# Loop order of the projection and the split of chunk 3's normalisation in a fused layer kernel

## What was changed

In the high part of the projection, from chunk 2 on, the outer loop goes over the output halves h and the inner one over the input halves d; for chunks 0 and 1 it stays the other way round. Chunk 3 joins the split normalisation: ACT normalises tiles 0 and 1 (`normalise_first`), DVE tiles 2 and 3 (`normalise_rest`, right behind `x_low` of chunk 2), and PE transposes that chunk tile by tile. Chunks 4 to 7 stay with ACT, with the count that PE waits for lowered by one.

```diff
@@ ACT, first_phase(k)
                 x_high(k + 1)
-                if k + 2 < CHUNKS:
+                if k + 2 == FIRST:
+                    normalise_first(k + 2, k % 2)
+                elif k + 2 < CHUNKS:
                     normalise(k + 2, k % 2)
                 if k < LATER:
                     take_ffn(k)
@@ DVE, first_phase(k, j)
                 to_filter_layout(k, 1)
                 if more >= 1:
                     x_low(k + 1)
+                if k + 2 == FIRST:
+                    normalise_rest(k + 2, j)
@@ PE
             def transposes(k, j):
-                pe.wait_ge(xn_done, k - FIRST + 1)
+                pe.wait_ge(xn_done, k - FIRST)
...
             def project_high(k, halves=range(KH)):
-                for d in range(KH):
-                    pe.wait_ge(hi_done[d], k + 1)
-                    for h in halves:
+                for a in range(KH):
+                    for c in halves:
+                        h, d = (a, c) if k >= 2 else (c, a)
+                        if h == halves[0]:
+                            pe.wait_ge(hi_done[d], k + 1)
                         if d == 0:
                             pe.wait_ge(p_done[h], k)
                         mm(pT_ps[h][:, :], W1h[:, d, h * P:(h + 1) * P], hi[buf[k]][d][:, :], start=(d == 0), stop=False)
...
             for k in range(2, CHUNKS - 1):
                 project(k)
-                transposes(k + 1, (k + 1) % 2)
+                if k + 1 == FIRST:
+                    first_transposes(k + 1, (k + 1) % 2)
+                else:
+                    transposes(k + 1, (k + 1) % 2)
                 if k < LATER:
                     feed_forward(k)
```

## The computation

```python
# x: (2, 2048, 256) float32; W1, W2, w: 256x256; memory_weights: 41x256
xn = layernorm(x)                                  # over the last axis, eps 1e-5
p  = xn @ W1 + bias1                               # the projection
p  = fsmn_memory(p, memory_weights)                # per channel: 40 taps along time, plus
                                                   # memory_weights[0] * (total - band_sum)
attn = p @ W2 + bias2
ffn  = xn @ (ternary(w) * alpha).T + ffn_bias
out  = x + attn + ffn
```

## Baseline

| what | value |
|---|---|
| time, median of 3 runs | 106.13 us (106.1 to 106.27) |
| time of the profiled execution | 106.17 us |
| its span in the trace | 104.4 us |
| PE busy | 98.0 us (94%) |
| DVE busy | 87.3 us (84%) |
| ACT busy | 66.8 us (64%) |
| POOL busy | 61.6 us (59%) |
| chain that ended last, by engine | PE 74%, DVE 10%, DMA 4%, ACT 4%, POOL 2% |

### One profiled run, no edit

One profiled execution on the slowest core, in us unless ns is written; L12 is line 12 of the kernel. 1 busy time (PEld: TensorE's weight loads), 2 busy tenths in 40 slices (PEclk: granted clock), 3 DMA queues, 4 the chain that ended last, 5 costly groups with the idle time before them and its releaser, 6 DMA issues.

```text
span 104.4 us, 3269 instructions
## 1 busy us (share of the span) xinstructions
PE 98.0 (94%) x1302; PEld 91.0 (87%) x1302; DVE 87.3 (84%) x181; ACT 66.8 (64%) x140; POOL 61.6 (59%) x104
## 2 busy tenths in 40 slices
PE   6947999999999999999999999999999999999980
PEld 6934779797788989898989999999999999999970
DVE  0659999899999989782956899999977999998960
ACT  5157249745979798888744044447988899995000
POOL 7925755568988988678792700000445489999100
DMA  2899811299998609993000000000000005376895
GB/s 53 259 352 251 225 39 30 55 361 312 275 154 126 103 6 162 168 140 77 0 0 6 0 6 6 0 6 6 0 6 6 0 0 193 133 255 223 269 340 203
DMA packets 29394, 12.55 MB, mean 120 GB/s; under 512 B 19440, under 2 KB 29380, under 8 KB 29380
## 3 DMA queue, kind: packets, MB, share of 16 engines
q1 hardware_dynamic: 29380, 12.35, 46.1%
HBM read 8.02 MB, written 4.33 MB: 118 GB/s over the span
## 4 chain that ended last, share of the span: by engine, by line
PE 74%; DVE 10%; DMA 4%; ACT 4%; POOL 2%; issue 2%; SPq 1%; POOLq 0%
PE xT_ps L783 10%; PE y_ps L783 10%; PE o_ps L712 6%; PE o_ps L713 6%; PE pT_ps L688 5%; PE pT_ps L696 4%; PE pT_ps L689 4%; PE xT_ps L678 4%; DMA W<-in_L_attn_W_dram 4%; DVE stats L469 3%; PE pT_ps L796 2%; PE pT_ps L804 2%; PE pT_ps L798 2%; PE o_ps L798 2%; PE xT_ps L798 2%
## 5 line engine op out<-in xcount | busy, mean ns | idle before, releaser
L305 POOL TENSOR_TENSOR lo<-p,hi 128x512 fp32r<-128x512 f32 x14 | 18.2, 1324 | 19.5 <-ACT hi L440 19.4
L299 POOL TENSOR_TENSOR x<-x,ffn 128x512 f32<-128x512 f32 x16 | 20.3, 1292 | 3.2 <-ACT ffn L362 3.2
L517 DVE STREAM_TRANSPOSE p<-pT_ps 128x512 f32<-128x512 f32 x16 | 17.1, 1106 | 4.7 <-PE pT_ps L696 4.7
L611 DVE STREAM_TRANSPOSE p<-T 128x512 f32<-128x512 f32 x16 | 16.9, 1092 | 0.0
L712 PE MATMUL o_ps<-wT,hi 128*128 128x256 f32 x64 | 16.4, 291 | 0.0
L330 ACT ACTIVATE xn<-x,shift,rstd 128x256 f32<-128x256 f32 x26 | 13.7, 591 | 3.9 <-POOL shift L282 3.9
L713 PE MATMUL o_ps<-wT,lo 128*128 128x256 f32 x64 | 15.7, 283 | 0.0
L469 DVE BATCH_NORM_STATS2 stats<-x 128x6 f32<-128x256 f32 x32 | 11.3, 405 | 3.5 <-DMA x<-n_L_attn_input_data_dram 3.5
L688 PE MATMUL pT_ps<-hi,W1h 128*128 128x512 f32 x32 | 12.8, 402 | 0.8 <-ACT hi L355 0.8
L264 POOL MEMSET T<- 128x768 f32 x16 | 11.2, 742 | 3.8 <-DVE xn L529 3.8
L689 PE MATMUL pT_ps<-hi,W1l 128*128 128x512 f32 x32 | 12.6, 395 | 0.0
(11 more groups left out here) (100 smaller groups left out, 208.9 us busy)
## 6 DMA issues: line engine op xcount, KB each, us to landing
out_dram<-x SPq DMA_DIRECT2D x15, 256.0 KB, 2.5
x<-n_L_attn_input_data_dram SPq DMA_DIRECT2D x7, 512.0 KB, 6.3
T<-padded_taps SPq DMA_DIRECT2D x16, 128.0 KB
x<-n_L_attn_input_data_dram SPq DMA_DIRECT2D x2, 256.0 KB, 2.9
W<-in_L_attn_W_dram SPq DMA_DIRECT2D x2, 256.0 KB, 4.2
ffn<-in_L_ffn_weight_dram SPq DMA_DIRECT2D x1, 256.0 KB, 4.5
W1out<-in_W1out_dram SPq DMA_DIRECT2D x1, 256.0 KB, 7.9
out_dram<-x SPq DMA_DIRECT2D x2, 128.0 KB, 2.2
```

The lines of the kernel that those rows point to most:

```text
L299: nc.gpsimd.tensor_tensor(at, at, ffn[u][:, :].rearrange("p (t c) -> p t c", t=2), ALU.add).then_inc(ffn_added[u], 1)
L305: nc.gpsimd.tensor_tensor(ylo[h][k % PAIRS][:, :], yT[h][:, k * N:(k + 1) * N], yhi[h][k % PAIRS][:, :].bitcast(f32), ALU.subtract).then_i ...
L517: V.transpose(dst.rearrange("p r b n -> p (b n) r"), pT_ps[h][:, :].rearrange("p (n i) -> p n i", i=L)[:, :, ::-1]).then_inc(p_done[h], 1)
L611: V.transpose(yT[h][:, k * N:(k + 1) * N].rearrange("p (n i) -> p n i", i=L), src).then_inc(turned[h], 1)
```

## On the chip

Change in run time: +1.8%.

The change made the kernel slower: 108.25 us median of 6 runs (107.67 to 108.7) beside 106.2 us for the kernel before (106.1 to 106.72). The ratio is 1.0178, with a 95% interval from 1.0136 to 1.0221. Now and then an execution falls into a slower state; each ratio in this document leaves those out, and so is not exactly the quotient of two medians. The profiled execution took 108.7 us, the slowest of the six, with a span of 106.9 us; the granted clock is 1.0 throughout, as before.

A forecast was written before the change was run, and what follows sets the result against it. PE was taken to set the end, gapless from chunk 3's feed-forward on. About 0.5 us won and 0.5 to 0.6 given back at chunk 4 net about +0.05 us: 106.18 us, between 105.8 and 106.45.

The forecast's parts named there:

- The stall in chunk 2's high part goes with the new loop order.: Chunk 2's high part: PE's weight load stood 0.45 us for the second bank, which is now wanted two matmuls later.
- DVE pays 0.73 us for its two tiles: Right ahead of chunk 4's statistics, on DVE without idle time there: its bank transpose moves from 26.86 to about 27.6 us.
- the way to a slower kernel: DVE's two tiles take longer beside POOL's additions, chunk 4's xn slips a further 0.3 us: about 106.5 us; slower had chance 0.23.
- Chunk 3's `xn` is whole 0.8 us earlier, and PE starts its transposes 0.5 us earlier.: Ahead of chunk 3's transposes: with two tiles on DVE, PE's 0.49 us wait for ACT's fourth tile goes.
- What DVE pays comes back through statistics, reciprocal, shift and ACT's `xn` of chunk 4, and PE waits there.: Reciprocal about 0.55 us later, chunk 4's xn near 32.5 us instead of 31.94, its transposes between 32.4 and 32.55.
- the sum: At chunk 4's transposes: about 0.5 us won and 0.5 to 0.6 given back, net about +0.05 us; no change, chance 0.55.
- Later chunks have slack.: Behind chunk 4: later chunks have more slack, as DVE then waits for PE; no size given.
- the prediction's own first step: From chunk 3's feed-forward on PE runs without a gap; time is won only if it starts earlier and never waits again.

## Review

### Why the prediction was wrong

It forecast 106.18 us, between 105.8 and 106.45 and so no change, and the kernel took 108.25 us beside 106.2. **The main cause is a collision of DVE with POOL:** the two tiles of chunk 3 that DVE now normalises fall on POOL's two additions of chunk 0, wait for them, and take 2.18 us instead of 0.73 in the first profile of the change and 2.84 us in a second, where the later tile waited out the memset behind the additions as well. The same instruction with POOL held back took 0.72 us; two instructions of the same size that add a tensor from PSUM (the PSUM form below), beside the same additions, took 0.84 us, and with them the kernel was as fast as before (ratio 1.0012, 0.9968 to 1.0056).

Point by point; spans are counted from DVE's subtraction for chunk 2, which lies ahead of the change's effect:

- *The stall in chunk 2's high part goes with the new loop order.* Right: PE's matmuls run through there. With the order alone nothing was gained (ratio 1.0020, interval around 1): PE's weight load waited 0.78 instead of 0.49 us for chunk 3's `xn`.
- *"DVE pays 0.73 us for its two tiles".* This is the step that failed. The 0.73 us were read where POOL was idle, in chunk 2. In chunk 3 the additions ran from 24.81 to 27.39 us, and the two tiles ended 0.15 us behind the first and the second. The term was too small by 1.45 us, and 1.31 us of it came through to the filter; in the second profile 2.11 us were missing and 1.95 came through. That the tiles may take longer beside POOL's additions was named as the way to a slower kernel, but priced at 0.3 us more: POOL's rows give about 1.29 us for each addition, and two of them stood there.
- *Chunk 3's `xn` is whole 0.8 us earlier, and PE starts its transposes 0.5 us earlier.* Right for tiles that do not collide: with the PSUM form it was whole 0.77 us and PE began 0.50 us earlier. In the change it was whole 0.57 us later, at 27.54 us instead of 26.78. PE lost nothing there, since six of the eight transposes ran meanwhile (the feed-forward behind them began after 3.62 us, against 3.70 before); it lost its lead, and the time was lost further on.
- *What DVE pays comes back through statistics, reciprocal, shift and ACT's `xn` of chunk 4, and PE waits there.* Right as a mechanism, and the sum was right for tiles that do not collide: with the PSUM form PE waited for chunk 4's `xn`, began its transposes 0.07 us earlier than before, and the way to the filter was 33.72 us against 33.75. With the collision the reciprocal came at 30.13 us instead of 28.16 and the transposes of chunk 4 at 33.92 instead of 32.48: 1.25 us later from the subtraction.
- *Later chunks have slack.* This holds for DVE and ACT, which were busy 18.87 and 18.59 us of the 24 from 35 to 59 us of the kernel after. PE was busy all 24.00 of them: what it loses at chunk 4 stays, as the prediction's own first step, that PE runs without a gap from there on, implies. With ACT made late ahead of chunk 4 by four unneeded copies in the kernel before, the kernel took 107.68 us beside 106.53.

The Trainium skill, SBUF — State Buffer, section "SBUF: two separate sides", says that a GpSimd instruction and a VectorE instruction in a two-port mode contend for one pair of SBUF ports, which is an exclusive lock: whichever of them starts first keeps the pair to its end, and the other blocks fully. The traces agree, with the tiles' ends 0.15 us behind POOL's instructions. The Trainium skill, VectorE: DVE Perf Modes, section "The perf-mode tier table", has `tensor_scalar` on fp32 in SBUF run at twice the base rate, and says under "Why PSUM operands drop a tier" that the mode with both SBUF read ports is ruled out by an operand in PSUM. The 2.18 and 0.84 us of the two forms agree; as they differ in the operation too, the runs do not show that the operand alone decides.

The kernel before had the additions, and their price, in its own trace. At the place where the two tiles were to go, the timeline of DVE and POOL shows:

```profile
25.17 1.36 DVE L469 BATCH_NORM_STATS2 stats<-x 128x6 f32<-128x256 f32 x4
...
24.61 2.55 POOL L299 TENSOR_TENSOR x<-x,ffn 128x512 f32<-128x512 f32 x2
```

The additions run from 24.61 to 27.16 us. The statistics that DVE did beside them were not slowed, though they read and write SBUF too: all 32 of that trace took 0.36 to 0.43 us each. So what stood at this place did not show the price. An instruction of two columns further on does:

```profile
58.02 1.28 DVE L603 TENSOR_SCALAR consty<-total,sums,b1sum 128x2 f32<-128x2 f32 x1
...
56.78 2.50 POOL L299 TENSOR_TENSOR x<-x,ffn 128x512 f32<-128x512 f32 x2 [2.18 <-ACT ffn L362]
```

It ends at 59.30 us, when POOL's addition does (56.78 + 2.50 = 59.28), and its twin right behind it takes 0.28 us. Another of two columns, a `tensor_tensor`, took 1.18 us from 52.20 us on and ended at 53.38, beside an addition that ended at 53.36 (52.06 + 1.30). No engine waited for the first there, so it stood in no list of waits.

What is left of the loss lies in the filter: 1.04 us in the first profile (the slowest of its six runs) and 1.08 us in the second, in stops of PE that end on "issue". They came with a late PE: the kernel before with ACT made late has 0.52 us of them, and the three kernels that lost no time ahead of the filter (the kernel before, the new loop order alone, the PSUM form) have none, in one profile of each. What PE waits for there stays open. The fastest run of the change is 1.57 us above the fastest of before (107.67 against 106.1), the medians 2.05 us apart: the collision's 1.3 to 1.95 us bear most of it.

### What to carry to other kernels

Before work goes to DVE, look at what POOL does in that stretch: a DVE instruction that reads and writes SBUF alone can take as long as POOL's instruction still has to run (here `tensor_scalar` did and the statistics did not), and if POOL's instructions follow each other it can lose the next turn as well. The price is to be read in the trace before, in any small DVE instruction that takes over a microsecond while POOL is busy. And time won on one engine ahead of a chain of other engines is worth only what the slowest link of that chain lets through: here 0.03 us of 0.50, even without the collision.

### What the runs showed of the hardware

- A `tensor_scalar` of DVE also waited for a memset of POOL, which reads nothing: in two profiles, of the change and of the split of chunk 3 alone, the second tile ended 0.14 and 0.15 us behind the memset, at 2.04 us for 256 columns. Where the tile got in first, the memset took 0.89 us instead of 0.74. Which of the two got in differed between two profiles of the change.
- `lo<-xT_ps,hi`, which reads PSUM and SBUF, was not slowed where it met an addition: the second of its pair ran from 24.77 to 25.44 us in the kernel after, POOL's addition began at 24.81, and neither took longer than elsewhere (0.67 and 1.29 us).
- PE's stops in the filter lie 128 tiles apart, behind tiles 639 and 767 of 768 in five profiles and behind 511 too in both of the change: that is 256 instructions, a weight load and a matmul for each tile. The profiles list ten packets of 0.16 MB in all on one instruction queue, about 16 KB each. That one waits for the other was not tried. The Trainium skill, Runtime: NRT & Kernel Launch, section "Instruction fetch mechanics", has instructions come in blocks of 256, and calls the cost of crossing into a new block mostly hidden; the spacing agrees, and here a stop is seen.
